# A graph layer with 49 fixed windows of target nodes, 25 steps a block, and the bias on VectorE

## What was changed

Windows are now the 49 fixed ones that begin at rows 0, 128, 256 and so on of `y_table`, fetched by plain DMAs, seven windows each. The edges of each window are a stretch of 18 x 128 = 2304 that begins at a computed place: VectorE counts, over every tenth edge of a 128-partition layout, the rows that lie below each window, TensorE adds up the partitions, and SyncE reads the 49 results into registers and loads the stretches of `src` and `dst`. Edges of the stretch that belong to another window are masked out. Routing begins four steps later, and the edges are prepared in two parts. A block has 24 steps of two windows and one of one window, which uses a third bank and buffer. The block's bias is added by VectorE in place of GpSimd.

```diff
-GC = 16
-NG = 52
+GC = 18
+NG = 49
 GE = 128 * GC
...
+BEGIN = 10
+LATE = 4
...
             sp.dma_start(bias_sb[:], bias3.rearrange("a d -> () a d").to_broadcast([128, 3, D])).then_inc(s_w, 16)
             sp.dma_start(wp_sb[:], wproj.rearrange("(c p) o -> p c o", p=128)).then_inc(s_w, 16)
+            sp.wait_ge(r_start, 1)
+            for w in range(NG):
+                begin = sp.value_load(starts[0:1, w:w + 1], min_val=0, max_val=E - GE)
+                for t, a in ((src_i, src), (dst_i, dst)):
+                    sp.dma_start(t[:, w * GC:(w + 1) * GC], a[bass.ds(begin, GE)].rearrange("(p c) -> p c", c=GC)).then_inc(r_win[int(w >= BEGIN)], 16)
             for a, b in HALVES:
                 sp.dma_start(x_sb[a:b, EARLY:NS, 0:D], x_v[a:b, EARLY:NS]).then_inc(s_in, 16)
...
-            def window(g):
-
-                gp.sem_inc(alone_gp, 1)
-                gp.indirect_dma_start(yy[:, g, 0:2 * D], None, y_table,
-                                      bass.IndirectOffsetOnAxis(ap=window_ix[:, g:g + 1], axis=0)).then_inc(w_in[g // WL], 16)
+            def windows(k):
+
+                a, b = k * WL, min(k * WL + WL, NG)
+                whole = min(b, N // 128)
+                gp.dma_start(yy[:, a:whole, 0:2 * D], y_table[a * 128:whole * 128].rearrange("(w p) d -> p w d", p=128)).then_inc(w_in[k], 16)
+                if b > whole:
+                    gp.dma_start(yy[0:N - whole * 128, whole, 0:2 * D], y_table[whole * 128:N]).then_inc(w_in[k], 16)
...
-                for g in range(NG):
-                    if g >= FREE:
-                        gp.wait_ge(v_qs, min(-(-((g + 1) * YW - NG * D) // (2 * D)), G))
-                    window(g)
+                for k in range(-(-NG // WL)):
+                    b = min(k * WL + WL, NG)
+                    wait(gp, v_qs, min(-(-(b * YW - FIRST) // (2 * D)), G))
+                    if b == NG:
+                        gp.memset(yy[:, NG - 1, :].bitcast(F32), 0.0).then_inc(p_one, 1)
+                        gp.wait_ge(p_one, 2)
+                    windows(k)
...
-            with gp.If(fast == 1):
-                for g in range(2):
-                    add_bias(g)
...
+                if isinstance(s, int) and s == 3:
+                    act.wait_ge(r_prep, 2)
...
+            def count(n, q):
 
                 pe.wait_ge(v_o, n + 1)
                 wait(pe, a_cn, n - 1)
-                for t in range(2):
-                    mm = pe.matmul(ps[:, par, t * 256:(t + 1) * 256], oht[:, buf, t, :], ohs[:, buf, t, :], start=True, stop=True)
+                buf = ring(q)
+                for t in of_step(q):
+                    mm = pe.matmul(ps[:, BANK[place_of(q)], t * 256:(t + 1) * 256], oht[:, buf, t, :], ohs[:, buf, t, :], start=True, stop=True)
                 mm.then_inc(pe_a, 1)
 
-            def add_up(n, q, par, first, last):
+            def add_up(n, q, first, last):
 
                 pe.wait_ge(a_cn, n + 1)
-                for t in range(2):
+                for t in of_step(q):
                     g = q * 2 + t
...
+            v.wait_ge(r_ld, 16)
+            then(v.tensor_scalar(row_i[:], dst_rows[:].rearrange("p (k r) -> p k r", r=ROW)[:, :, 0:1].rearrange("p k a -> p (k a)"),
+                                 -63.5, 1.0 / 128, ALU.add, ALU.mult))
+            then(v.tensor_copy(row_w[:, 0:NR], row_i[:]))
+            over_w = [128, NG, NR2 // 2, 2]
+            then(v.tensor_tensor(below[:].rearrange("p (w k b) -> p w k b", w=NG, b=2),
+                                 row_w[:].rearrange("p (a k b) -> p a k b", a=1, b=2).to_broadcast(over_w),
+                                 iota_w[:].rearrange("p (w a b) -> p w a b", a=1, b=2).to_broadcast(over_w), ALU.is_lt))
+            then(v.tensor_reduce(row_n[:], below[:].rearrange("p (w k) -> p w k", w=NG), mybir.AxisListType.X, ALU.add))
+            v.sem_inc(r_rows, 1)
+            v.wait_ge(pe_rows, 1)
+            then(v.tensor_scalar(start_f[:], ps[0:1, 4, 0:NG], float(ROW), -float(ROW), ALU.mult, ALU.add))
+            then(v.tensor_scalar(starts[:], start_f[:], 0.0, float(E - GE), ALU.max, ALU.min))
+            v.sem_inc(r_start, 1)
+            v.sem_inc(r_prep, 1)
+
+            def prepare(w0, w1):
+
+                a, b = w0 * GC, w1 * GC
+                v.wait_ge(r_win[int(w0 > 0)], 32 * (w1 - w0))
+                then(v.tensor_scalar(nb_i[:, a:b], src_i[:, a:b], (NS + 1) / 2, 1.0 / NS, ALU.add, ALU.mult))
+                then(v.scalar_tensor_tensor(tile_f[:, a:b], nb_i[:, a:b], -float(NS), src_i[:, a:b], ALU.mult, ALU.add))
+                then(v.tensor_scalar(blk_i[:, a:b], tile_f[:, a:b], 0.5, -0.25, ALU.mult, ALU.add))
+                then(v.tensor_copy(blk[:, a:b], blk_i[:, a:b]))
+                then(v.scalar_tensor_tensor(half_f[:, a:b], blk_i[:, a:b], -2.0, tile_f[:, a:b], ALU.mult, ALU.add))
+                then(v.scalar_tensor_tensor(vs[:, a:b], half_f[:, a:b], 128.0, nb_i[:, a:b], ALU.mult, ALU.add))
+                then(v.tensor_tensor(vd[:, a:b].rearrange("p (g c) -> p g c", c=GC), dst_i[:, a:b].rearrange("p (g c) -> p g c", c=GC),
+                                     base_f[:, w0:w1].rearrange("p (g a) -> p g a", a=1).to_broadcast([128, w1 - w0, GC]), ALU.subtract))
+                then(v.tensor_scalar(held[:, a:b], vd[:, a:b], 1.0, 128.0, ALU.max, ALU.min))
+                then(v.tensor_tensor(valid[:, a:b], held[:, a:b], vd[:, a:b], ALU.is_equal))
+                then(v.tensor_tensor(blk[:, a:b], blk[:, a:b], valid[:, a:b], ALU.mult))
+
+            def first_part():
+
+                prepare(0, BEGIN)
+
+            def second_part():
+
+                prepare(BEGIN, NG)
+                v.sem_inc(r_prep, 1)
+
+            def checks():
+
+                then(v.tensor_reduce(good[:, 1:2], valid[:], mybir.AxisListType.X, ALU.add))
                 v.wait_ge(r_r, NG)
-                then(v.tensor_reduce(top[:, 2:3], rank[:], mybir.AxisListType.X, ALU.max))
-                then(v.tensor_scalar(good[:, 0:1], top[:, 0:1], 128.0, None, ALU.is_le))
-                then(v.tensor_scalar(good[:, 1:2], top[:, 1:2], 1.0, None, ALU.is_ge))
-                then(v.tensor_scalar(good[:, 2:3], top[:, 2:3], 127.0, None, ALU.is_le))
-                then(v.tensor_tensor(good[:, 0:1], good[:, 0:1], good[:, 1:2], ALU.mult))
-                v.tensor_tensor(good[:, 3:4], good[:, 0:1], good[:, 2:3], ALU.mult).then_inc(r_ready, 1)
+                then(v.tensor_reduce(top[:, 0:1], rank[:], mybir.AxisListType.X, ALU.max))
+                v.tensor_scalar(good[:, 0:1], top[:, 0:1], 127.0, None, ALU.is_le).then_inc(r_ready, 1)
 
...
+            run_mixed(v, [(AHEAD, NS, stats1), (LATE + 1, NG, pick_rank), (AHEAD, NS, stats2),
+                          (AHEAD + 3, NS, xt_low), (LATE, NG, hot_block), (LATE + 1, NG, sum_rank), (AHEAD + 4, NS, keys), (LATE, NG, count_own), (LATE, NG, values), (LATE + 1, NG, hot_rank), (AHEAD + 4, NS, low)],
+                      AHEAD + 7, {2: first_part, 4: second_part, LATE + NG + 1: checks})
+            fit()
...
+                for q in range(6, QP):
+                    hot_slots(q, q, ring(q))
+                    if q == 22:
+                        v.wait_ge(v_bias, 2)
+                        v.wait_ge(v_at, G)
+                        add_bias(0)
...
+                        if q == 22:
+                            add_bias(i)
```

More of the change, by code:

```diff
@@ L14 @@
 E = 106250
-GC = 16
-NG = 52
+GC = 18
+NG = 49
 GE = 128 * GC
 EC = NG * GC
+FC = 16
+FG = 52
+FE = 128 * FC
+EF = FG * FC
+ROW = 10
+ER = E // 128
+NR = ER // ROW
+NR2 = NR + 1
+BEGIN = 10
+LATE = 4
 NI = NS // 2
 NW = NI * GC
-QP = NG // 2
+QP = (NG + 1) // 2
 RING = 8
@@ L25 @@
 NE, H = 32, 64
-LAST = (NG - 1) * GC
-TWICE = NG * GE - E
 YW = 2 * D + 2
 W1_AT = -(-NE * (D + 1) // YW)
-FREE = 25
+FIRST = 14080
+FREE = FIRST // YW
 PG = 80
@@ L37 @@
 XB = 8
-WL = 5
-BEHIND = 2736
+WL = 7
+BEHIND = 4288
 AHEAD = 1
@@ L116, in ring, with place_of, of_step @@
     return q % RING if q < QP - TAIL else RING + q - (QP - TAIL)
+def place_of(q):
+    return 2 if q == QP - 1 else q % 2
+def of_step(q):
+    return range(min(2, NG - 2 * q))
 def gps_layer(nc, x, src, dst, wkv, wyz, wq, wproj, bias3, rw, rb, w1, w2, out):
@@ L134, in gps_layer @@
         mhalf = sb("mhalf", [128, 1])
-        pcol = sb("pcol", [128, 1])
         nobody = sb("nobody", [128, XR])
-        twice = sb("twice", [128, GC])
         iota_b = sb("iota_b", [128, 256], BF16)
-        window_ix = sb("window_ix", [128, NG], U32)
+        starts = sb("starts", [1, NG], I32)
         fits = sb("fits", [1, 1], I32)
@@ L156, in gps_layer @@
         base_f = rt("base_f", [128, NG])
-        win_f = rt("win_f", [128, NG])
+        valid = rt("valid", [128, EC], BF16)
+        row_n = rt("row_n", [128, NG])
+        start_f = rt("start_f", [1, NG])
+        iota_w = rt("iota_w", [128, 2 * NG], BF16)
+        row_w = rt("row_w", [128, NR2], BF16)
         iota_i = rt("iota_i", [128, NW], BF16)
@@ L195, in gps_layer @@
         routing.close()
```

(134 more changed lines are left out.)

14 lines of the change are left out of this document (2 added, 12 removed).

## The computation

```python
xn = layernorm(x)
agg = segment_sum(xn[dst], src)          # edge_index = (src, dst): gathered by dst, summed by src
mean = agg / max(count(src), 1)
x = x + (xn @ W1.T + b1 + mean @ W2.T + b2) + linear_attention(xn)   # attention has bproj
xf = layernorm(x)
e = argmax(xf @ router_w.T + router_b)
x = x + relu(relu(xf @ W1[e] + b1[e]) @ W2[e] + b2[e])
```

## Baseline

| what | before |
|---|---|
| time, median of 3 runs (range) | 1389.17 us (1387.8 to 1389.46) |
| the profiled execution's time / its span | 1388.3 us / 1385.6 us |
| TensorE busy, share of the span | 1296.9 us, 94% |
| VectorE | 1127.3 us, 81% |
| ScalarE | 676.6 us, 49% |
| GpSimd | 450.6 us, 33% |
| chain that ended last | TensorE 70%, VectorE 17%, issue 8% |

### Profiler output for the unedited kernel

The page is one execution under the profiler, slowest core; times in us unless marked ns, Lnnn a source line. Parts: engine busy times, 40 slices in busy tenths (PEclk is TensorE's granted clock), DMA queues, the critical chain, the costliest instruction groups (busy, mean ns, idle before and its releaser), DMA issues.

```text
span 1385.6 us, 34694 instructions
## 1 busy us (share of the span) xinstructions
PE 1296.9 (94%) x9990; PEld 1169.6 (84%) x9990; DVE 1127.3 (81%) x4265; ACT 676.6 (49%) x1531; POOL 450.6 (33%) x649
## 2 busy tenths in 40 slices
PE   1999999999899999999999999999999999985994
PEld 0788888888679999999999999999999999974773
DVE  5999999998997788888888888888777888864773
ACT  1566666666124444444444444444444444433772
POOL 3233443333671022222222222222222222223775
PEclk9999999999899999999999999999999999996998
DMA  9411111111689200000000000000000000043651
GB/s 221 71 41 40 44 41 40 44 44 46 168 205 278 62 9 8 8 8 8 8 8 8 8 8 8 11 12 8 8 8 8 8 8 8 8 130 101 200 173 39
DMA packets 66973, 74.66 MB, mean 54 GB/s; under 512 B 22626, under 2 KB 50128, under 8 KB 66741
## 3 DMA queue, kind: packets, MB, share of 16 engines
q1 hardware_dynamic: 41702, 45.87, 12.7%
q0 software_dynamic: 17728, 26.61, 7.0%
q10 hardware_dynamic: 7504, 1.74, 0.6%
HBM read 37.78 MB, written 40.44 MB: 56 GB/s over the span
## 4 chain that ended last, share of the span: by engine, by line
PE 70%; DVE 17%; issue 8%; DVEq 1%; DMA 1%; POOL 1%; ACT 0%; POOLq 0%; ACTq 0%
PE ps L898 23%; PE ps L899 22%; PE ps L888 10%; DVE ohr L1132 4%; PE ps L1028 3%; DVE vals L1110 3%; PE ps L809 3%; PE ps L1037 3%; PE ps L792 2%; PE ps L1018 2%; DVE x_sb L1279 1%; DVE den L1212 1%; DMA dst_i<-in_dst 1%; DVE yt L1168 1%; PE ps L908 1%
## 5 line engine op out<-in xcount | busy, mean ns | idle before, releaser
L898 PE MATMUL ps<-yy,cnt_T 128*126 128x258 f32 x2600 | 700.9, 303 | 7.3 <-DVE x_sb L1279 5.8
L899 PE MATMUL ps<-yy,cnt_T 128*126 128x256 f32 x2600 | 647.6, 281 | 0.0
L718 ACT CAST cnt_T<-ps 128x512 fp32r<-128x512 f32 x650 | 379.8, 588 | 429.7 <-PE ps L888 426.8
L898 PEld LDWEIGHTS ps<-yy,cnt_T 128*126 128x126 f32 x2600 | 488.0, 188 | 17.2 <-DVE x_sb L1279 9.6
L899 PEld LDWEIGHTS ps<-yy,cnt_T 128*126 128x126 f32 x2600 | 487.7, 188 | 0.0
L1250 DVE TENSOR_SCALAR ohs<-iota_b,cols 128x256 bf16<-128x256 bf16 x1300 | 379.9, 293 | 0.0
L1249 DVE TENSOR_SCALAR oht<-iota_b,cols 128x128 bf16<-128x128 bf16 x1300 | 333.6, 257 | 9.7 <-PE ps L888 3.7
L888 PE MATMUL ps<-ohs,oht 128*128 128x256 bf16 x1300 | 250.2, 277 | 0.0
L568 POOL TENSOR_SCALAR fve<-x_sb 125x1 f32<-125x1 f32 x50 | 13.6, 273 | 349.3 <-DVE x_sb L1294 313.9
L1274 DVE TENSOR_SCALAR cm<-ps 125x2 f32<-125x2 f32 x25 | 4.0, 160 | 127.3 <-PE ps L899 127.3
L888 PEld LDWEIGHTS ps<-ohs,oht 128*128 128x128 bf16 x1300 | 79.5, 98 | 28.7
(11 more groups left out here) (195 smaller groups left out, 2068.3 us busy)
## 6 DMA issues: line engine op xcount, KB each, us to landing
y_table<-yt SPq DMA_DIRECT2D x50, 250.0 KB
tokens_in<-nobody SPq DMA_DIRECT2D x2, 5200.0 KB, 29.6
xs<-tokens_in SPq DMA_DIRECT2D x40, 260.0 KB, 2.9
x_sb<-in_x SPq DMA_DIRECT2D x1, 4928.0 KB
w_sb<-in_w SPq DMA_DIRECT2D x1, 2088.1 KB
w_sb<-in_w SPq DMA_DIRECT2D x1, 2048.0 KB
out<-ys,xs POOLq DMA_INDIRECT x80, 2.5
yy<-y_table,window_ix POOLq DMA_INDIRECT x52, 3.7
```

What stands on the lines that cost most here:

```text
L718: act.copy(cnt_T[par][:].rearrange("p t h n -> p (t h n)"), ps[:, par, :]).then_inc(a_cn, 1)
L898: pe.matmul(ps[0:NB + 1, 2 + h, 0:D + 2], w, yy[:, g, D:YW], start=(first and t == 0), stop=False)
L899: mm = pe.matmul(ps[0:NB + 1, 2 + h, 0:D], w, yy[:, g, 0:D], start=False, stop=(last and t == 1))
```

## Timing with the edit

Slower: a run takes 3.3% more time than it did.

The changed kernel took 1434.39 us (1432.3 to 1437.6, four runs) against 1388.49 us before in the same comparison: a ratio of 1.0332, 95% interval 1.0308 to 1.0356. It is slower. The profiled execution took 1432.3 us, its span is 1430.5 us. TensorE was busy 1261.1 us (88% of the span), VectorE 1111.7 us (78%), ScalarE 654.7 us (46%), GpSimd 374.5 us (26%). Every engine has less to do than before and the program takes longer, so the time went into waiting.

A forecast was written before the change was run, and what follows sets the result against it. The prediction took VectorE to bound the projections and TensorE the block sums. It summed 42 + 23 + 6 - 2 - 44 = 25 us slower, 1414 us, range 1380 to 1435, with chance 0.68 of slower.

The forecast's parts named there:

- the delay: Start of the projections: 49 windows at 1.25 us hold VectorE and the load of x behind them; 42 us slower.
- the rest of the projections: Projections apart from the delay: 23 us for wider routing, 6 us for steps with tiles alone, 2 us less for checks.
- The block sums: Block sums, TensorE the limit: 375 matmuls fewer at 0.118 us, 44 us saved; the half step at a block's end hides.
- The bias: Block sums: one VectorE addition a block in place of GpSimd work fits in VectorE's idle time; worth nothing.
- The wider routing: Projections: groups of 18 columns for 16 add half a microsecond on some 46 steps of full VectorE, 23 us.
- The row count: Start of the kernel: the count that the window beginnings need is ready at perhaps 17 us.
- The chance to be faster: Start: SyncE issues a window's two loads in about 0.6 us, delay some 10 us, 1382 us in all; chance 0.25.

## Afterwards

### Why the prediction was right, and where its sizes were off

The forecast was slower, at 1414 us with a range to 1435 us; 1434.39 us is slower and stands 0.6 us inside the range. The main cause is shown: SyncE reads 49 window beginnings into registers and issues 98 loads one by one, from 17.7 to 94.9 us. VectorE, whose order is fixed, waits 15.79 us for the first ten windows, 53.70 us for the last one, and 8.70 us more for the load of x that stands behind them. With six loads at fixed places and VectorE's work kept (some edges are left out, so it is no kernel to use), the kernel took 1371.27 us: 1.4% less than the kernel before, and 65 us less than the changed one by the ratios to before.

The direction was forecast for the right reason. That the time fell inside the range is in part luck: the sum put the delay 25.5 us too low and the rest of the projections 6.5 us too high, and with the delay alone put right it would have given some 1440 us, past the range's end.

**The block sums.** The forecast was 375 matmuls fewer at 0.118 us, 44 us saved. Measured: the stretch went from 819.7 to 776.4 us, 43.3 us. Right, in mechanism and size, and the half step at a block's end cost nothing that shows.

**The bias.** The forecast was that its place is worth nothing. With the bias put back on GpSimd the ratio to before was 1.0357 against 1.0332, intervals overlapping, and the block sums were 2.1 us longer. Right within what can be told.

**The wider routing.** The forecast was half a microsecond on some 46 steps and 27 us in sum for the rest of the stage (23 and 6 more, 2 less). Measured: 20.5 us from the seventh tile's statistics to the end of routing. The term was too large. From the seventh tile on VectorE had 47 groups left to route, and 46 before the change: 6.52 us a group after, 6.22 us before, so 0.3 us more on each of 46 and one group of 6.5 us more (an estimate by division). The three operations that the term was priced from grew by 0.33 us together in the mean (0.38 us by their medians, an eighth), and the smaller ones add nothing that shows.

**The delay at the beginning.** This is the step of the sum that was mis-sized: 42 us were forecast, 67.5 us were measured. The forecast had SyncE need 1.25 us a window, 61 us in all, from issues of 0.36 to 0.43 us and a guess for the register; the 49 windows took 77.2 us, 16 us more. With the same 98 loads at constant addresses a window took 0.95 us and the kernel 1408.35 us (1.2% slower than before), so the register and the address are 0.59 us a window; the forecast had left 0.4 to 0.5 us for them, and 0.7 to 0.9 us for the two issues. The other part is the load of x. It was taken as landed when its issue ended, 23 us after its beginning; it landed 31.9 us after it (94.86 to 126.76 us), 9 us more. That the load of x, and not the windows, would be the last to hold VectorE was right; with x issued early on ScalarE's queue instead, the kernel still took 1423.34 us, 13 us less by the ratios. The row count was as guessed: ready at 17.7 us for 17.

**The chance to be faster** was priced at two issues in 0.6 us. The issues alone took 0.71 us of a window's 1.54, and 0.95 us without any register, and at that price the kernel was still 1.2% slower than before.

The Trainium skill says (DMA: Bandwidth & Descriptors, Issuing engines are not separate DMA queues) that issuing from several engines saves only the sequencer's time, which is usually small beside the DMA itself. Here the trace differs: a load of 9,216 bytes (128 rows of 18 edges of four bytes) landed 1.7 us after its issue, but the sequencer's time for the 98 loads, 77.2 us in all, set when the last one landed.

Why did the delay not hide? Before the change a step of the stage was VectorE's to the full (99.61 us of 100), and after it VectorE was busy for 300.41 of the 306.54 us from the seventh tile to the end of routing, so what VectorE loses at the start it cannot win back. Whether a later place for the second preparation, with tiles going on meanwhile, would hide the loads was not tried; nor was x ahead of the windows together with fewer loads.

### What to carry to other kernels

Price a loop of small loads with computed addresses by the issuing engine: register read, address and issues come to a time of their own, here 1.54 us for two loads that land 1.7 us after their issue, and that time times the count is when the last one can land. Then look at which engine waits for the last one, and at what stands behind the loop on the same queue: one large load that nobody thought of moving may be held as well, here while the DMA engines had little to do (share 0.13 from 20 to 94 us). Take the end of a large load from its landing and not from its issue. A saving in a later stage, here 43 us, came in full and was still outweighed by 67.5 us at the beginning.

### What the runs showed of the hardware

The load of x, 5.6 MB in two DMAs, landed 31.9 us after its issue began in the changed kernel, 31.6 us with six loads at fixed places for the windows (27.14 to 58.72 us) and 32.2 us with 98 loads at constant addresses (64.32 to 96.48 us). Its issue ended after 16.95, 15.72 and 16.14 us, so the end of an issue says little of when the data are there. In these stretches the 16 DMA engines were full: their share was 0.99, 1.03 and 0.98. In the changed kernel:

```profile
94.86:126.76 31.90, 15.29 (x88) 12.78 (x88) 19.39 (x32) 5.02 (x16) 3.36 (x4) 0.71 0.99 186
```

TensorE's granted clock was 0.50 of full speed, 1.2 GHz, from 60 to 100 us, where TensorE ran nothing, and 0.90 in the mean from 100 to 200 us, where it stood at 1.00 before the change.

The 52 indirect DMAs of GpSimd went from the attention and eight plain ones came (the last group of windows takes two); GpSimd's busy time in that stretch fell from 53.93 to 8.14 us, and the stretch did not get shorter (74.5 and 76.1 us). It was VectorE's, 71.58 us busy before and 71.91 us after.

With the bias put back on GpSimd, VectorE was busy 621.32 us in the block sums; in a kernel on the same chip in which VectorE adds the bias, 25 additions of 0.68 us, 17 us, it was busy only 618.00 us. So GpSimd's 25 additions of 1.28 us lengthened VectorE's other instructions by some 20 us. The Trainium skill (SBUF — State Buffer, SBUF: two separate sides) describes a port pair that the two engines lock for a whole instruction; the lengthening fits that. A second pair of rows shows such a wait singly. The operation that writes the 49 window beginnings took 1.70 us in the changed kernel and ended at 17.65 us, when a GpSimd subtraction beside it ended (17.61 us); with x on ScalarE's queue GpSimd had nothing to do then, and the same operation took 0.18 us. In the three other kernels that were run it also ended within 0.04 us of the subtraction's end. The rows of the changed kernel, then of the one with x on ScalarE's queue:

```profile
15.27 2.34 POOL L503 TENSOR_TENSOR wyz_l<-w_raw,wyz_h 128x1024 fp32r<-128x1024 f32 x1
15.95 1.70 DVE L1094 TENSOR_SCALAR starts<-start_f 1x49 int32<-1x49 f32 x1
```

```profile
15.95 0.18 DVE L1094 TENSOR_SCALAR starts<-start_f 1x49 int32<-1x49 f32 x1
```
